# Router weights split over VectorE, GpSimd and ScalarE in fewer operations, and each low-rank merge in a step of its own

## The diff under test

The transposes that bring the logits back become a matmul with `fold`, a 16 x 8 matrix of two identities, which adds the two halves. VectorE then makes z in one operation. ScalarE makes the tanh and, with its absolute value, the distance. The zone mask, the ranks and the fall-back mask move to GpSimd: the sums over 8 experts are three pairwise additions, and one comparison against a matrix of tiny tie breakers takes the place of four operations. VectorE keeps the exponentials (three operations) and the weights (six), with one common normalization. Router A's logits now come after the product of step 0, its exponentials in step 1 and its weights in step 2. The low-rank products move from steps 1, 3, 5 to 1, 4, 7; the merges from two each in steps 2, 4, 6 to one each in 2, 3, 5, 6, 8, 9; the rounding follows one step later; router B of that stage starts two steps later.

```diff
 PER_LOAD, STAGED = MATS, 4
+LOW_RANK_AT, MERGED_AT, ROUNDED_AT = (1, 4, 7), (2, 3, 5, 6, 8, 9), (3, 4, 6, 7, 9, 10)
...
     def pe_logits_back(self):
-        pe, e = self.nc.tensor, 2 * EXPERTS
+        pe, e = self.nc.tensor, EXPERTS
         pe.wait_ge(self.lg_saved, self.r + 1)
         pe.sem_inc(self.keep["passed"], 1)
         for j in range(self.n):
-            ins = pe.transpose(self.banks[-1][:, j * e:(j + 1) * e], self.b["lg"][:, j * P:(j + 1) * P],
-                               self.keep["ident"][0:e, 0:e])
+            ins = pe.matmul(self.banks[-1][:, j * e:(j + 1) * e], self.b["lg"][:, j * P:(j + 1) * P],
+                            self.keep["fold"][:], start=True, stop=True)
         ins.then_inc(self.lgT_ready, 1)
 
 
 
+    def dve_link(self, ins):
...
+    def pool_link(self, ins):
+
+        self.signals.pool_links += 1
+        ins.then_inc(self.signals.pool_chain, 1)
+        self.nc.gpsimd.wait_ge(self.signals.pool_chain, self.signals.pool_links)
...
     def dve_logits(self):
-        dve, v, e = self.nc.vector, self.part, EXPERTS
+        dve = self.nc.vector
         dve.wait_ge(self.lgT_ready, self.r + 1)
-        lgT = self.banks[-1][:, 0:self.n * 2 * e].rearrange("p (j e) -> p j e", e=2 * e)
-        dve.tensor_copy(v("lg2"), lgT).then_inc(self.lgT_saved, 1)
-        dve.wait_ge(self.lgT_saved, self.r + 1)
-        self.link(dve.tensor_tensor(v("z0"), v("lg2")[:, :, 0:e], v("lg2")[:, :, e:], ALU.add))
-        dve.tensor_scalar(v("z"), v("z0"), self.keep["inv_temp"][:, 0:1], None, ALU.mult).then_inc(self.z_done, 1)
-
-    def act_tanh_logits(self):
+        lgT = self.banks[-1][:, 0:self.n * EXPERTS].rearrange("p (j e) -> p j e", e=EXPERTS)
+        dve.tensor_scalar(self.part("z"), lgT, self.keep["inv_temp"][:, 0:1], None, ALU.mult).then_inc(self.z_done, 1)
+
+    def act_distance(self):
+
         act = self.nc.scalar
         act.wait_ge(self.z_done, self.r + 1)
         act.activation(self.part("th"), self.part("z"), ACT.Tanh, scale=0.5).then_inc(self.th_done, 1)
-
-    def dve_distance(self):
-
-        dve, v = self.nc.vector, self.part
-        dve.wait_ge(self.th_done, self.r + 1)
-        self.link(dve.tensor_scalar(v("sig"), v("th"), 0.5, 0.5, ALU.mult, ALU.add))
-        self.link(dve.tensor_scalar(v("diff"), v("sig"), GOLD_C, None, ALU.subtract))
-        dve.scalar_tensor_tensor(v("dist"), v("diff"), -1.0, v("diff"), ALU.mult, ALU.max).then_inc(self.dist_done, 1)
-        self.link(dve.tensor_scalar(v("below"), v("z"), 0.0, None, ALU.is_le))
-        self.link(dve.scalar_tensor_tensor(v("zone"), v("z"), LOGIT_LO, v("below"), ALU.is_ge, ALU.mult))
+        act.wait_ge(self.th_done, self.r + 1)
+        act.activation(self.part("dist"), self.part("th"), ACT.Abs, bias=self.keep["off_center"][:, 0:1],
+                       scale=0.5).then_inc(self.dist_done, 1)
 
     def act_tanh_dist(self):
         act, te, dist = self.nc.scalar, self.part("te"), self.part("dist")
@@ -309,53 +309,54 @@
         act.activation(te[:, 0], dist, ACT.Tanh, scale=-0.5 / 0.1).then_inc(self.te_done, 1)
         act.activation(te[:, 1], dist, ACT.Tanh, scale=-0.5 / 0.3).then_inc(self.te_done, 1)
 
-    def dve_ranks(self):
-
-        dve, v, n, e = self.nc.vector, self.part, self.n, EXPERTS
+    def pool_sum(self, src, halves, quarters, out):
+
+        pool = self.nc.gpsimd
+        steps = src, halves, quarters
+        for a, b in zip(steps, steps[1:]):
+            w = b.shape[-1]
+            self.pool_link(pool.tensor_tensor(b, a[..., 0:w], a[..., w:2 * w], ALU.add))
+        self.pool_link(pool.tensor_tensor(out, quarters[..., 0], quarters[..., 1], ALU.add))
+
+    def pool_masks(self):
+
+        pool, v, n, e = self.nc.gpsimd, self.part, self.n, EXPERTS
+        mask = v("mask")
+        pool.wait_ge(self.z_done, self.r + 1)
+        pool.tensor_scalar(v("below"), v("z"), 0.0, None, ALU.is_le)
+        self.pool_link(pool.tensor_scalar(v("first"), v("z"), LOGIT_LO, None, ALU.is_ge))
+        self.pool_link(pool.tensor_tensor(mask[:, 0], v("first"), v("below"), ALU.mult))
+        self.pool_sum(mask[:, 0], v("halves"), v("quarters"), v("in_zone"))
+        self.pool_link(pool.tensor_scalar(v("none"), v("in_zone"), 0.5, None, ALU.is_lt))
         d_i = v("dist").unsqueeze(3).to_broadcast([P, n, e, e])
         d_j = v("dist").unsqueeze(2).to_broadcast([P, n, e, e])
         flat = "p j a b -> p j (a b)"
-        dve.wait_ge(self.dist_done, self.r + 1)
-        self.link(dve.tensor_tensor(v("closer"), d_j, d_i, ALU.is_lt))
-        self.link(dve.tensor_tensor(v("tied"), d_j, d_i, ALU.is_equal))
-        self.link(dve.tensor_tensor(v("tied_first").rearrange(flat), v("tied").rearrange(flat),
-                                    self.keep["tril"][:].unsqueeze(1).to_broadcast([P, n, e * e]), ALU.mult))
-        self.link(dve.tensor_tensor(v("ahead"), v("closer"), v("tied_first"), ALU.add))
-        self.link(dve.tensor_reduce(v("rank"), v("ahead"), AX.X, ALU.add))
+        pool.wait_ge(self.dist_done, self.r + 1)
+        self.pool_link(pool.tensor_tensor(v("farther"), d_j, d_i, ALU.subtract))
+        self.pool_link(pool.tensor_tensor(v("behind").rearrange(flat), v("farther").rearrange(flat),
+                                          self.keep["ties"][:].unsqueeze(1).to_broadcast([P, n, e * e]), ALU.subtract))
+        self.pool_link(pool.tensor_scalar(v("ahead"), v("behind"), 0.0, None, ALU.is_lt))
+        self.pool_sum(v("ahead"), v("halves_i"), v("quarters_i"), v("rank"))
+        self.pool_link(pool.tensor_scalar(v("first"), v("rank"), 2.0, None, ALU.is_lt))
+        pool.tensor_tensor(mask[:, 1], v("first"), self.per_token("none"), ALU.mult).then_inc(self.mask_done, 1)
 
     def dve_exponentials(self):
 
         dve, v = self.nc.vector, self.part
         dve.wait_ge(self.te_done, 2 * self.r + 2)
-        self.link(dve.tensor_scalar(v("num"), v("te"), 1.0, None, ALU.add))
-        self.link(dve.tensor_scalar(v("den"), v("te"), -1.0, 1.0, ALU.mult, ALU.add))
-        self.link(dve.reciprocal(v("rden"), v("den")))
-        self.link(dve.tensor_tensor(v("ex"), v("num"), v("rden"), ALU.mult))
-
-    def dve_fall_back(self):
-
-        dve, v = self.nc.vector, self.part
-        self.link(dve.tensor_tensor(v("w_in"), v("ex")[:, 0], v("zone"), ALU.mult))
-        self.link(dve.tensor_reduce(v("w_sum"), v("w_in"), AX.X, ALU.add))
-        self.link(dve.tensor_scalar(v("none"), v("w_sum"), 1e-8, None, ALU.is_lt))
-        self.link(dve.scalar_tensor_tensor(v("fb"), v("rank"), 2.0, v("ex")[:, 1], ALU.is_lt, ALU.mult))
-
-    def dve_closest(self):
-        dve, v = self.nc.vector, self.part
-        self.link(dve.tensor_reduce(v("fb_sum"), v("fb"), AX.X, ALU.add))
-        self.link(dve.tensor_scalar(v("fb_clip"), v("fb_sum"), 1e-8, None, ALU.max))
-        self.link(dve.reciprocal(v("fb_r"), v("fb_clip")))
-        self.link(dve.tensor_tensor(v("fb_gate"), v("fb_r"), v("none"), ALU.mult))
+        self.dve_link(dve.tensor_scalar(v("den"), v("te"), -1.0, 1.0, ALU.mult, ALU.add))
+        self.dve_link(dve.reciprocal(v("rden"), v("den")))
+        self.dve_link(dve.scalar_tensor_tensor(v("ex"), v("te"), 1.0, v("rden"), ALU.add, ALU.mult))
 
     def dve_weights(self):
         dve, v = self.nc.vector, self.part
-        self.link(dve.tensor_tensor(v("fb_w"), v("fb"), self.per_token("fb_gate"), ALU.mult))
-
-        self.link(dve.tensor_tensor(v("w_all"), v("w_in"), v("fb_w"), ALU.add))
-        self.link(dve.tensor_reduce(v("all_sum"), v("w_all"), AX.X, ALU.add))
-        self.link(dve.tensor_scalar(v("all_clip"), v("all_sum"), 1e-8, None, ALU.max))
-        self.link(dve.reciprocal(v("all_r"), v("all_clip")))
-        self.link(dve.tensor_tensor(self.w_fin[:, 0:self.n], v("w_all"), self.per_token("all_r"), ALU.mult))
+        dve.wait_ge(self.mask_done, self.r + 1)
+        self.dve_link(dve.tensor_tensor(v("chosen"), v("ex"), v("mask"), ALU.mult))
+        self.dve_link(dve.tensor_tensor(v("w_all"), v("chosen")[:, 0], v("chosen")[:, 1], ALU.add))
+        self.dve_link(dve.tensor_reduce(v("all_sum"), v("w_all"), AX.X, ALU.add))
+        self.dve_link(dve.tensor_scalar(v("all_clip"), v("all_sum"), 1e-8, None, ALU.max))
+        self.dve_link(dve.reciprocal(v("all_r"), v("all_clip")))
+        self.dve_link(dve.tensor_tensor(self.w_fin[:, 0:self.n], v("w_all"), self.per_token("all_r"), ALU.mult))
...
+        pool.memset(keep["off_center"][:], 0.5 - GOLD_C)
...
+        dve.tensor_tensor(keep["fold"][:], ident[0:2 * EXPERTS, 0:EXPERTS], ident[0:2 * EXPERTS, EXPERTS:2 * EXPERTS],
+                          ALU.add).then_inc(small_done, 1)
...
     def gpsimd(pool):
+        router_a.pool_masks()
+
         def scale_b(b):
             part = slice(blocks[b][0][0], blocks[b][0][-1] + 1)
             n = part.stop - part.start
@@ -955,12 +961,14 @@
 
             pool.wait_ge(before["x_added"], TILES)
             attn_b.pool_constants()
-            pieces.pool_low(PIECES - MERGED)
```

(105 more changed lines are left out.)

## The computation

```python
def _router_weights(x, Wr, temperature):
    logits = jnp.einsum('btd,de->bte', x, Wr)                  # 8 experts
    inhibition = jax.nn.sigmoid(logits / temperature)
    in_zone = (inhibition >= GOLDEN_LOWER) & (inhibition <= GOLDEN_UPPER)
    distance = jnp.abs(inhibition - GOLDEN_CENTER)
    w = jnp.exp(-distance / 0.1) * in_zone.astype(x.dtype)
    wsum = w.sum(axis=-1, keepdims=True)
    no_expert = wsum < 1e-08
    fb = jnp.exp(-distance / 0.3)
    _, top2 = jax.lax.top_k(fb, 2)
    fb_mask = jax.nn.one_hot(top2, E, dtype=x.dtype).sum(axis=-2)
    fb_w = fb * fb_mask
    fb_w = fb_w / jnp.clip(fb_w.sum(axis=-1, keepdims=True), 1e-08)
    w = jnp.where(no_expert, fb_w, w)
    return w / jnp.clip(w.sum(axis=-1, keepdims=True), 1e-08)

weights = _router_weights(x, Wr, temperature)
gate = jnp.einsum('btd,edf->ebtf', x, Wg)
up = jnp.einsum('btd,edf->ebtf', x, Wu)
gate = gate.at[:2].add(jnp.einsum('btd,edr,erf->ebtf', x, Ga, Gb))   # low rank, experts 0 and 1
up = up.at[:2].add(jnp.einsum('btd,edr,erf->ebtf', x, Ua, Ub))
mid = jax.nn.silu(gate) * up
out = jnp.einsum('ebtf,efd->ebtd', mid, Wd)
out = out.at[:2].add(jnp.einsum('ebtf,efr,erd->ebtd', mid[:2], Da, Db))
return jnp.einsum('bte,ebtd->btd', weights, out)
```

## Where the time went without the edit

| | |
|---|---|
| median of 3 runs | 315.22 us (312.29 to 320.16) |
| profiled execution, its own time | 314.09 us |
| span of its slowest core (core 1) | 312.3 us |
| spans of the eight cores | 302.9 to 312.3 us |
| TensorE matmul busy | 267.0 us, 86% |
| VectorE busy | 193.3 us, 62% |
| ScalarE busy | 118.2 us, 38% |
| GpSimd busy | 70.1 us, 22% |
| the chain that ended last | TensorE 63%, VectorE 21%, ScalarE 5%, GpSimd 1% |
| mean granted TensorE clock of core 1 | 0.916 |

### Its profile

How to read it: one execution, slowest core, us unless ns; L and a number is a source line. 1 busy time by engine, 2 the same in 40 slices (tenths; PEclk the granted TensorE clock), 3 DMA queues, 4 the chain that set the end, 5 groups by cost and what they waited for, 6 DMA issues and landing times.

```text
span 312.3 us, 7302 instructions; the slowest of 8 cores (302.9 to 312.3 us)
## 1 busy us (share of the span) xinstructions
PE 267.0 (86%) x2838; PEld 231.1 (74%) x2838; DVE 193.3 (62%) x539; ACT 118.2 (38%) x306; POOL 70.1 (22%) x106
## 2 busy tenths in 40 slices
PE   8789686598589999899996597998885999999992
PEld 3446565587378999899996355776674999899992
DVE  4418336647678657886565559788457566876552
ACT  3446431223133433233337237675531243333330
POOL 1476722100304300011222147365200100000000
PEclk9799987589599999999999759799998799999999
DMA  6993500023000000000003001000000000010000
GB/s 190 302 305 121 199 3 4 2 67 96 1 2 1 0 2 0 2 1 3 0 2 67 0 0 40 14 3 2 2 0 0 3 0 2 0 36 1 4 0 34
DMA packets 8018, 11.81 MB, mean 38 GB/s; under 512 B 1165, under 2 KB 3886, under 8 KB 7984
## 3 DMA queue, kind: packets, MB, share of 16 engines
q1 hardware_dynamic: 7260, 11.22, 11.7%
q10 hardware_dynamic: 724, 0.13, 0.2%
HBM read 9.90 MB, written 0.52 MB: 33 GB/s over the span
## 4 chain that ended last, share of the span: by engine, by line
PE 63%; DVE 21%; issue 6%; ACT 5%; DMA 1%; POOL 1%; DVEq 0%; ACTq 0%; POOLq 0%
PE f_gate_ps L894 12%; PE f_out_ps L894 12%; PE f_up_ps L894 12%; PE aa_qkv_ps L749 4%; PE f_misc_ps L1315 3%; DVE f_up_ps L1068 3%; DVE f_mid_lo L1085 2%; PE aa_att_ps L777 2%; PE aa_s_ps L764 2%; ACT f_mid_hi L996 2%; DVE keep_x L1050 2%; PE at_pT_ps L1753 2%; PE at_yT_ps L1776 2%; DMA keep_x<-in_x 1%; ACT at_probsT L1590 1%
## 5 line engine op out<-in xcount | busy, mean ns | idle before, releaser
L996 ACT CAST f_mid_hi<-f_up_ps 128x256 fp32r<-128x256 f32 (+1 forms) x64 | 25.1, 393 | 78.8 <-DVE f_up_ps L1068 77.6
L894 PE MATMUL f_out_ps<-keep_w_hi,f_mid_hi 128*128 128x256 f32 x144 | 42.4, 294 | 7.3 <-DVE f_mid_lo L1085 7.2
L1068 DVE TENSOR_TENSOR f_up_ps<-f_up_ps,f_silu 128x256 f32<-128x256 f32 (+1 forms) x64 | 29.1, 454 | 27.3 <-PE f_up_ps L894 26.7
L1085 DVE TENSOR_TENSOR f_mid_lo<-f_up_ps,f_mid_hi 128x256 fp32r<-128x256 f32 (+1 forms) x64 | 28.7, 448 | 23.8 <-ACT f_mid_hi L996 23.4
L894 PE MATMUL f_out_ps<-keep_w_lo,f_mid_hi 128*128 128x256 f32 x144 | 41.1, 286 | 0.0
L894 PE MATMUL f_out_ps<-keep_w_hi,f_mid_lo 128*128 128x256 f32 x144 | 41.1, 285 | 0.0
L987 ACT ACTIVATE f_silu<-f_gate_ps 128x256 f32<-128x256 f32 (+1 forms) x64 | 25.9, 405 | 38.2 <-PE f_gate_ps L894 38.2
L408 POOL TENSOR_TENSOR keep_w_lo<-aa_stage,keep_w_hi 128x512 fp32r<-128x512 f32 x24 | 29.9, 1274 | 36.1 <-ACT keep_w_hi L403 36.1
L1050 DVE SCALAR_TENSOR_TENSOR keep_x<-f_out_ps,keep_w_fin,keep_x 128x256 f32<-128x256 f32 x72 | 33.5, 475 | 6.5 <-issue 3.2
L894 PEld LDWEIGHTS f_out_ps<-keep_w_hi,f_mid_hi 128*128 128x128 f32 x144 | 28.0, 194 | 9.1 <-DVE f_mid_lo L1085 7.6
L894 PEld LDWEIGHTS f_out_ps<-keep_w_lo,f_mid_hi 128*128 128x128 f32 x144 | 28.0, 194 | 0.0
(11 more groups left out here) (219 smaller groups left out, 621.4 us busy)
## 6 DMA issues: line engine op xcount, KB each, us to landing
aa_stage<-in_pieces SPq DMA_DIRECT2D x8, 768.0 KB, 9.2
aa_wa<-in_wa SPq DMA_DIRECT2D x1, 768.0 KB, 7.6
out<-keep_x SPq DMA_DIRECT2D x4, 128.0 KB, 1.7
keep_x<-in_x SPq DMA_DIRECT2D x1, 384.0 KB, 4.7
aa_lowA<-in_lowA SPq DMA_DIRECT2D x1, 384.0 KB, 15.2
aa_lowB<-in_lowB SPq DMA_DIRECT2D x1, 384.0 KB, 14.7
ab_w<-in_wb SPq DMA_DIRECT2D x1, 384.0 KB, 3.3
at_vw<-ab_v SPq DMA_DIRECT2D x4, 96.0 KB, 2.6
```

Of the source, the lines that this page charges most:

```text
L894: ins = pe.matmul(out_ap, a, b, start=(n == 1), stop=(n == 3 * len(pairs)))
L996: act.copy(mid_hi[s % MIDS][:, cols], up_ps[k][:, cols]).then_inc(hi_done, 1)
L1068: dve.tensor_tensor(up_ps[k][:, cols], up_ps[k][:, cols], silu[k][:, cols], ALU.mult).then_inc(mid_done, 1)
L1085: dve.tensor_tensor(mid_lo[s % MIDS][:, cols], up_ps[k][:, cols], mid_hi[s % MIDS][:, cols].bitcast(F32), ALU.subtract).then_inc(lo_done, 1)
```

## Forecast, written ahead of the run

TensorE bounds the expert stages except at their heads, where it waits for VectorE; first head 5 us plus 1.5 us clock less 1.2, second 3.5 plus 1.5, together about 10, slightly reduced: 306.0 us, 8 in 10 between 301.0 and 311.5.

## Timing with the edit

The kernel now needs 4.0% less time.

The changed kernel takes 302.83 us (median of 6 runs, 300.57 to 312.16), against 315.35 us before. The ratio is 0.960, with a 95% interval of 0.956 to 0.964: 4% faster. Every kernel here also has slow executions, in which the cores of one die show a lower granted clock and the time is some per cent longer; medians hold all runs, and ratios leave the slow ones out.

A forecast was written before the change was run, and what follows sets the result against it.

The forecast's parts named there:

- 21 of 31 operations off VectorE: Between router logits and weights: five rank operations about 0.3 us each, sixteen others about 0.2 us; about 4.8 us less, second head.
- The head of the second stage: Start of the second expert stage: gives back about 3.5 us of TensorE's 4.7 us wait and 1.5 us of clock.
- about 2 us of clock in the rows: At each expert stage's head: gate products after the wait take 1.28 instead of 0.72 us; lower clock adds about 2 us.
- GpSimd ready about when it is asked: Router masks: zone about 1.7 us, two tiles' ranks about 3.3 us (three: 4.5), ready about when step 2 asks for weights.
- The strongest way to the slower side: GpSimd operations take twice the estimate while VectorE is busy; weights 5 us late at each head; about 322 us.
- The head of the first stage: Start of the first expert stage: gives back about 5 of 6.5 us of waits and 1.5 us of clock, less 1.2 us.
- a new wait in step 9: First expert stage, step 9: TensorE newly waits for the last merge, about 1.2 us.
- take a little off the sum: Whole kernel: a little off the gain of about 10 us, as the slowest core may differ and other cores wait less.

## Afterwards

### Why the prediction was right, and where its terms were off

**The main cause.** The kernel became 4% faster because VectorE no longer works through most of the router in steps 0 to 2 of the expert stages, where TensorE waited for what stood behind the router in VectorE's order. With only the router changed, and the low-rank merges left as they were, the kernel took 302.36 us, against 302.83 us with everything changed and 313.6 to 315.4 us before. With only the merges rearranged it took 315.24 us, 0.5% slower than before: the first block of the first stage was 1.7 us shorter and its second 3.5 us longer, where the old router B had to be moved into two steps for this run.

**Moving the work and shortening it both counted.** The prediction took both as one term, 21 of 31 operations off VectorE. With the shorter router left wholly on VectorE (21 operations) the second stage's first block took 41.4 us, against 42.6 us before and 37.0 us with the masks on GpSimd. So 1.2 of the 5.6 us came from the shorter formulation (the distance on ScalarE is part of it) and 4.4 us from the masks' place. In the first stage's first block the same kernel took 58.7 us, against 62.4 us before and 56.8 us with the masks on GpSimd: 3.7 us without the move, the merge schedule included, and 1.9 us by it. The whole kernel then took 0.978 of the time before, where the change took 0.960. By the blocks the move is 8.1 of the 12.4 us (1.8 us of it in the first stage's second block), by these ratios it is 1.8 of the 4.0 per cent.

**The head of the second stage: the wait right, the clock a little small.** The prediction gave it 3.5 us of wait and 1.5 us of clock, 5.0 us, though it had itself read about 2 us of clock in the rows. TensorE's wait fell from 4.7 to 1.2 us, that is 3.5 us. The six down, gate, up and down products after the wait took 1.65, 1.28, 1.28 and 1.10 us before, and 0.99, 0.71, 0.71 and 0.72 us after: 2.2 us less. Together that is 5.7 us, and the block is 5.6 us shorter.

**GpSimd ready about when it is asked: right, within 0.6 us.** The estimate was 5.0 us for the 15 operations with two tiles. The trace has 5.4 us, from 221.89 to 227.24 us. The same stretch on VectorE:

```profile
226.28 0.42 DVE L1086 TENSOR_TENSOR f_mid_lo<-f_up_ps,f_mid_hi 128x256 fp32r<-128x256 f32 x1 [0.44 <-ACT f_mid_hi L1000]
227.27 0.19 DVE L354 TENSOR_TENSOR keep_r_chosen<-keep_r_ex,keep_r_mask 128x32 f32<-128x32 f32 x1 [0.56 <-POOL keep_r_mask L341]
```

VectorE stood still for 0.56 us until the mask was there, so GpSimd is now on the chain that holds TensorE up at this head. In the first stage, with three tiles, the last mask operation started at 74.98 us and took 0.23 us, and VectorE asked at 75.44 us. The strongest way to the slower side, operations at twice the estimate, did not come: GpSimd took 0.40 to 0.54 us for the operations on 128 elements, where 0.46 us had been read. The Trainium skill, "GPSIMD Engine Reference", section 3.1, puts a two-input elementwise operation on GpSimd at about twice VectorE's time, for 2048 elements. At the small sizes here the factor is lower: the subtraction on 128 elements took 0.40 us on GpSimd and 0.29 us on VectorE.

**The head of the first stage: the sum was right by luck.** The prediction expected 5.3 us net, and the block is 5.6 us shorter. But it counted only 5 of the 6.5 us of waits, and all of them went: router and schedule together leave no wait from 64 to 96 us, and with the router alone 2.3 us stay. Against that it set a new wait in step 9, for the last merge before the next router's transposes, and that term was too small, so that the two errors offset each other. With the router alone changed, the block takes 57.2 us; the schedule takes 0.4 us more off. The prediction had 1.2 us for step 9. The wait was 2.0 us on all eight cores, and on six of the eight cores the gate and up products behind it ran slower (core 2; start us, us, what):

```profile
100.09 0.61 DVE aa_stage L432
100.69 0.04 issue
100.74 0.44 PE f_misc_ps L229 x2
101.17 1.71 PE f_gate_ps L898 x6
102.89 1.76 PE f_up_ps L898 x6
104.65 1.44 PE f_out_ps L898 x12
106.09 0.22 PE f_misc_ps L229 x2
106.31 0.96 PE f_gate_ps L898 x6
```

Six gate products take 1.71 us instead of 0.96 us, and six up products 1.76 us instead of 0.96 us: 1.5 us on top of the 2.0 us. The granted clock was 0.50 there. With the last merge put one step earlier and nothing else changed, the block fell by 2.8 us, from 56.8 to 54.0 us. The prediction counted the clock where waits go away and forgot it where a wait comes. The schedule's loss in step 9 is nearly as large as what it gains at the head, which is why it is worth 0.4 us as it stands, and would be worth 3.2 us with the last merge a step earlier (57.2 to 54.0 us).

**What the prediction did not have.** The second block of the first stage became 1.2 us shorter (44.0 to 42.8 us). Before, VectorE ended router B between the last step of one block and the first of the next, and TensorE waited 1.0 us there for the low part of the product, on every core. With the router alone changed, the block took the same 42.8 us. The prediction looked only at router A. Its last step, to take a little off the sum because other cores wait less, was also wrong. In the second stage the first block takes 37.0 us on every core, and the last product of all ends, in the median of the cores, at 291.3 us instead of 302.9 us. The predicted 306.0 us is 3 us too high: the second block's 1.2 us, 0.6 us at the second head, 0.3 us at the first and the 0.8 us taken off the sum make 2.9 us. The measured time is well inside 301.0 to 311.5 us.

### What to carry to other kernels

When the engine that bounds a kernel waits at a stage's head for a helper that works in order, add up what the helper runs there that nobody needs yet, and give that to an idle engine, even one that is slower per operation, as long as it is ready when its result is asked for. Before a batch is spread over more steps, look at who waits for the last of it: here the schedule gained only 0.4 us, because the last merge came to stand in the step that needed it. A new wait of TensorE can cost slow products behind it on top of its own length, as it did here on six of eight cores, so count both when waits are added as well as when they are taken away.

### What the runs showed of the hardware

The granted clock does not answer to a wait of the same length in the same way on every core. In the kernel after, cores 2 and 4 both waited 2.0 us in step 9, and the granted clock of the 5 us before the wait was 1.00 on both. Core 2 then ran the next products at a granted clock of 0.50, as above, while core 4 stayed at 1.00, on the same instructions (start us, us, what):

```profile
97.26 0.61 DVE aa_stage L432
97.86 0.04 issue
97.91 0.44 PE f_misc_ps L229 x2
98.35 0.96 PE f_gate_ps L898 x6
99.31 0.96 PE f_up_ps L898 x6
```

The stretch from these transposes to the next block took 21.2 us on six cores and 19.7 us on two; the granted clock (0.50 is 1.2 GHz, 1.00 is 2.4 GHz) goes with the difference on cores 2 and 4. What decides between them was not tested.

Very small operations cost GpSimd little more than VectorE. On 16 elements in each partition the product of two masks took 0.22 us on GpSimd and 0.17 us on VectorE. What adds up is the step from one dependent operation to the next: 0.07 us on GpSimd against 0.02 us on VectorE in the chain rows, about 1 us of GpSimd's 5.4 us over the 15 operations.
